# TensorE's order written out by hand, the first keys projected in two banks, and the first queries taken ahead of the second lot

## Chip, cores and metric

One Trainium2 chip, all eight NeuronCores, one launch. Each core computes a quarter of the rows of one of the two sequences and needs nothing from the others. The metric is the device time of the slowest core in microseconds (us).

## What is computed

A transformer layer with attention and a dense branch side by side: batch 2, 1024 positions, width 128, 16 heads of width 8, causal mask.

```python
xn = layernorm(x)
Q, K, V = heads(xn @ WQ), heads(xn @ WK), heads(xn @ WV)
score = einsum('bhqd,bhkd->bhqk', Q, K) / sqrt(8) + mask
score = exp(score - max(score)); score /= sum(score)
attn = (score @ V).transpose(0, 2, 1, 3).reshape(B, S, E) @ WO
dense = bf16(fp8(xn) @ fp8(kernel)) + bias
return x + attn + dense
```

## The kernel before

Core (b, share) takes the queries share, share + 4, share + 8, ... of sequence b: 256 queries, in eight strips of 32, against all 1024 keys, in eight tiles of 128. Tokens come in three chunks: its own 256 queries, the first 512 keys, the second 512 keys; `LOTS` puts the first two chunks in one lot, the third in another.

**The start.** VectorE takes the statistics of a lot, ScalarE the deviation (`take_std`), VectorE its reciprocal (`take_rstd`) and the normalised tiles (`normalise`, `normalise_tile`). TensorE turns them (`turn_x`), ScalarE copies them (`take_xnT`), TensorE projects them (`project`) to a PSUM bank (`proj`) and ScalarE copies that to `qk` (`take_qk`). The projected queries and keys are cut into three bf16 parts: ScalarE rounds (`cut_part`), POOL subtracts (`take_rest`, `take_low`). Transfers (`spread_queries`, `spread_keys`) put the parts on the partitions of `qt` and `kr`, where later matmuls of bf16 read them. Ten transfers of keys are on SP's queue, two on ScalarE's.

**Maxima.** The 16 heads go in four groups of four. For each group, ten banks of maxima (`A_BANKS`, written "bank g.i": bank i of group g) give the scores of all strips against their keys, in the other orientation: queries on partitions, so that VectorE takes the maximum along the free axis (`take_max`, lines 578 and 582). A bank is four matmuls, one of each head, of 64 rows by 32 columns of the array (line 735); heads 0 and 1 use one half of the rows, heads 2 and 3 the other, and the halves change places from one bank to the next (`half_of`). Banks on the diagonal get the mask by four more matmuls (line 741). Group 0 doesn't wait for the transfers: it reads `q_first` (the queries times a pattern of heads, line 562) and `qk` in fp32. Groups 1 to 3 read `qt` and `kr`. The banks lie in a ring of three PSUM banks, which they share with the turns: an operation waits until the one three before it has been taken off (`wait_bank`). After the tenth bank VectorE joins the halves and cuts the maxima into three bf16 parts (`join_max`, `take_max_rest`, `take_max_low`, lines 591 to 601). `turn_max` (T; lines 752 and 760) puts them beside the queries; ScalarE (VectorE for the last group) copies the result to `qz`.

**Steps.** A group has five steps over the key tiles. `scores` (S; lines 792 and 798) makes scores minus maxima for four heads into one of two pairs of PSUM banks; ScalarE takes the exponential of up to 1024 columns (line 498) into `probs`, a ring of `P_RING` buffers; `values` (V; line 811) multiplies with the values and a column of ones. After a group's last V, ScalarE copies the sums (`take_out`), `turn_out` (O; line 770) turns them, VectorE divides. `project_v` (line 682) makes the values' projections v0 and v1, `dense_product` (D) the dense branch, from operands that POOL quantises in the background.

**Order.** Each engine works through its instructions in order. TensorE's order is the list `PLAN`. `plan()` builds it: group 0's ten banks, then the banks of groups 1 to 3 one by one, with a step put in after the m-th bank as `STEP_AFTER` says, its V two steps behind (`PV_LAG`); x2 (the second turning of x), p2 (the projection of the second keys), v0 and v1 are put in by the loop at the end of the TensorE program, after banks 0.1, 0.2, 0.7 and 0.9. ScalarE and VectorE go through `PLAN` and `UNITS` for their side of it, in the same order. In letters (A a bank, x, p, v as above):

```
AAxApAAAAAvAAvAATAAAASAASAASVAAAASVAATSVAASVAAVSAASVOAASVAATSVAASVAAVSDSVOTSVSVSVVSSVOSVSVVVO
```

Of the kernel before, what the change touches and what calls it, by code (L numbers as in the profile page):

```python
# [63 lines left out]
S_RING = 2  # L64
A_RING = 3
A_BANK = 4
P_RING = 4

PV_LAG = 2

STEP_AFTER = [6, 8, 10, 14, 16, 18, 20, 22, 24, 26, 28, 30, 31, 32, 32, 34, 34, 34, 34, 34]
TURN_AFTER = [2, 16, 26, 32]
DENSE_AFTER = 30

OUT_LAG = 0

TURN_ON_ACT = (0, 1, 2)

# [50 lines left out]

def plan():

    ops = [("A", 0, i) for i in range(len(A_BANKS))]
    turned, steps, total, banks = 0, 0, NG * NSTEP, (NG - 1) * len(A_BANKS)
    m = 0
    while m < banks or steps < total:

        while turned < NG and m == TURN_AFTER[turned]:
            ops.append(("turn", turned))
            turned += 1
        while steps < total and m >= STEP_AFTER[steps]:
            values = [("values", steps - PV_LAG)] if steps >= PV_LAG else []
            g, k = divmod(steps - PV_LAG, NSTEP)

            ops += values + [("scores", steps)] if k == NSTEP - 1 else [("scores", steps)] + values
            if k == OUT_LAG and g > 0:
                ops.append(("turn out", g - 1))  # L150
            steps += 1
        if m == DENSE_AFTER:
            ops.append(("dense", 0))
        if m < banks:
            ops.append(("A", m // len(A_BANKS) + 1, m % len(A_BANKS)))
        m += 1
    for n in range(total - PV_LAG, total):
        ops.append(("values", n))
    return ops + [("turn out", NG - 1)]


PLAN = plan()
UNITS = [op for op in PLAN if op[0] not in ("scores", "values")]
UNIT_AT = {unit: u for u, unit in enumerate(UNITS)}

FREED = [sum(unit[0] != "turn" for unit in UNITS[:u + 1]) for u in range(len(UNITS))]
# [2 lines left out]
def layer_kernel(nc, xk, xq, w_in, wf, s_in, s_k, bias, consts_in, bits_in, out):  # L169
    ctx = ExitStack()  # L170
    with ctx:
# [3 lines left out]
        def sem(name):  # L175
            return ctx.enter_context(nc.semaphore(name))
# [54 lines left out]
        ps_out = ps[:, 7, 0:SQ]  # L231

        TURN_BANKS = [0, 1, 2]
        Q_BANK, K_BANKS, V_BANKS = 3, [0, 1], [7, 3]
        ps_y, ps_attT = ps[:, 0:QT, 0:D], ps[:, QT:2 * QT, 0:128]

        x_loaded = [sem(f"x_loaded{n}") for n in range(len(CHUNKS))]
# [18 lines left out]
        turned = sem("turned")  # L256
        xnT_ready = sem("xnT_ready")
        projected = sem("projected")
        qk_ready = sem("qk_ready")
        v_ready = sem("v_ready")  # L260
        v_copied = sem("v_copied")
        q_first_ready = sem("q_first_ready")
        part_ready = [sem(f"part_ready{p}") for p in range(NP)]
        rest_ready = sem("rest_ready")
# [30 lines left out]
        def proj(n):  # L295
            return ps[:, ([Q_BANK] + K_BANKS)[n], 0:CHUNKS[n][1] * 128]
# [13 lines left out]
            for i in Q_TERMS[p]:  # L310
                eng.dma_start(qt[i:128:8, :, :].rearrange("p a t -> p (a t)"), parts[:, p, 0:SQ]).then_inc(q_loaded, 16)

        def spread_keys(eng, p, n):

            eng.wait_ge(part_ready[p], n + 2)
            for i in K_TERMS[p]:
                eng.dma_start(kr[i:128:8, n, :, :].rearrange("p a t -> p (a t)"), parts[:, p, CUTS[n + 1]]
                              ).then_inc(k_loaded[n], 16)

# [9 lines left out]
        @block.sync  # L329
        def _(sp):  # L330

            load_x(sp, 0, xq)
            sp.dma_start(consts[:], consts_in).then_inc(consts_loaded, 16)
            load_x(sp, 2, xk[1])
            for n, w in enumerate((s_in, s_k)):
                sp.dma_start(scales[:, n:n + 1], w.rearrange("(a n) -> a n", a=1).broadcast_to([128, 1])).then_inc(f_loaded, 16)
            sp.dma_start(bias_sb[:], bias.rearrange("(a n) -> a n", a=1).broadcast_to([128, D])).then_inc(f_loaded, 16)
            sp.dma_start(wf_sb[:], wf).then_inc(f_loaded, 16)

            sp.wait_ge(qt_zero, 1)
            spread_queries(sp, 0)
            sp.wait_ge(rows_set, 1)
            spread_keys(sp, 0, 0)
            spread_keys(sp, 1, 0)
            spread_queries(sp, 2)
            spread_keys(sp, 2, 0)
            spread_keys(sp, 0, 1)
            spread_keys(sp, 2, 1)  # L350

            sp.wait_ge(y_done, QT)
            sp.dma_start(out.rearrange("(t p) d -> p t d", p=128), y[:]).then_inc(stored, 16)
            sp.wait_ge(stored, 16)
# [72 lines left out]
        def _(act):  # L427
# [19 lines left out]

            def take_qk(n):
                act.wait_ge(projected, n + 1)
                act.activation(qk[:, CUTS[n]], proj(n), ACT.Copy).then_inc(qk_ready, 1)  # L450

            def cut_part(p, n):

                if p == 0:
                    act.wait_ge(qk_ready, n + 1)
                else:
                    act.wait_ge(rest_ready, n + 1)
                act.activation(parts[:, p, CUTS[n]], (qk, rest)[p][:, CUTS[n]], ACT.Copy).then_inc(part_ready[p], 1)  # L458
# [6 lines left out]
            take_std(0)  # L465
            take_xnT(0)
            take_xnT(1)
            take_std(1)
            take_qk(0)
            cut_part(0, 0)  # L470
            take_qk(1)
            cut_part(0, 1)
# [4 lines left out]
            cut_part(1, 1)  # L477
            take_qk(2)
            cut_part(0, 2)
            cut_part(1, 2)  # L480
            spread_keys(act, 1, 1)
            act.wait_ge(vr_set, 2)
# [34 lines left out]
        def _(dve):  # L517
# [36 lines left out]
            take_moments(1)  # L554


            take_rstd(1)
            normalise(1, LOTS[1][0:2])
            dve.wait_ge(consts_loaded, 16)
            dve.wait_ge(qk_ready, 1)  # L560
            for a in range(J // 2):
                last = dve.tensor_scalar(q_first[:, a, :], qk[:, 0:SQ], const("heads")[:, a:a + 1], None, ALU.mult)  # L562
            last.then_inc(q_first_ready, 1)
            normalise(1, LOTS[1][2:])


            dve.wait_ge(f_loaded, 64)
# [84 lines left out]
        def _(pe):  # L652
# [16 lines left out]
            def project(n):  # L669

                first, tiles = CHUNKS[n]
                pe.wait_ge(w_loaded[0], 16)
                pe.wait_ge(xnT_ready, n + 1)
                pe.matmul(proj(n), w_sb[:, min(n, 1), :],  # L674
                          xnT[:, first * 128:(first + tiles) * 128], start=True, stop=True).then_inc(projected, 1)

            def project_v(n):

# [30 lines left out]
            def max_scores(g, i):  # L709
# [3 lines left out]
                if g == 0:  # L713
                    pe.wait_ge(q_first_ready, 1)
                    pe.wait_ge(qk_ready, 2 if i < SECOND_HALF else 3)
                elif g == 1 and i in (0, SECOND_HALF):
                    wait_rows(i // SECOND_HALF)
                pieces = A_BANKS[i]
# [107 lines left out]
            for op in PLAN:  # L826
                if op[0] == "A":
                    max_scores(op[1], op[2])
                    if op == ("A", 0, 1):
                        turn_x(2)  # L830
                    if op == ("A", 0, 2):
                        project(2)
                    if op == ("A", 0, SECOND_HALF + 1):
                        project_v(0)
                    if op == ("A", 0, len(A_BANKS) - 1):
                        project_v(1)
                elif op[0] == "turn":
                    turn_max(op[1])
                elif op[0] == "dense":
                    dense_product()  # L840
                elif op[0] == "turn out":
                    turn_out(op[1])
                elif op[0] == "scores":
                    scores(op[1])
                else:
                    values(op[1])
# [76 lines left out]
```

## Time and profile before

| | before |
|---|---|
| median of three runs | 66.04 us (65.99 to 66.43) |
| profiled execution | 66.01 us |
| span of its slowest core, first to last instruction | 64.4 us (cores: 63.2 to 64.4) |
| TensorE busy | 52.2 us (81%) |
| VectorE busy | 39.0 us (61%) |
| ScalarE busy | 32.5 us (50%) |
| GpSimd busy | 28.9 us (45%) |
| chain that ended last | PE 53%, DVE 22%, issue 11%, DMA 6%, ACT 2% |

The profile takes the slowest core of one execution. PE is TensorE's matmuls, PEld its weight loads, DVE is VectorE, ACT ScalarE, POOL GpSimd, SP the engine that only issues transfers; SPq and ACTq are the queues. The busy share is a mean over stages with different limits, so it doesn't say what bounds a stage; the order of time and the waits do.

### The profile page before, as it was taken

What the parts mean: (1) busy time and instruction counts of PE and PEld (TensorE: products, weight loads), DVE (VectorE), ACT (ScalarE), POOL (GpSimd) and SP (SyncE); (2) the same over time, 40 slices, a digit from 0 to 9 for tenths busy, and PEclk for the clock granted to TensorE, in tenths of its full rate; (3) what the DMA queues carried; (4) which work ended last, traced back from release to release, by engine and by line L of the source; (5) the groups of instructions that cost most, each with busy time, mean ns of one, the idle gap of its engine ahead of it and who ended that gap; (6) DMA issues with size and microseconds to landing.
All of it is one profiled execution on the core that took longest, in us unless ns stands there. A gap on an engine that the chain in (4) does not pass through costs nothing.

```text
span 64.4 us, 2545 instructions; the slowest of 8 cores (63.2 to 64.4 us)
## 1 busy us (share of the span) xinstructions
PE 52.2 (81%) x950; PEld 27.2 (42%) x950; DVE 39.0 (61%) x117; ACT 32.5 (50%) x49; POOL 28.9 (45%) x43
## 2 busy tenths in 40 slices
PE   0999598199969995799787999798989999994530
PEld 0333062042216882348145565335456657451310
DVE  2509695967286368999699298997467700320230
ACT  0180128826433309648623669462649689982300
POOL 4996220582764878777958798800000400000000
PEclk9999999999999999999999999999999999999955
DMA  0797510047763890000000000000000000000002
GB/s 0 120 230 179 142 30 13 16 112 186 207 164 85 228 238 3 5 10 0 0 15 0 0 10 0 0 0 10 0 0 10 5 0 10 0 0 0 10 0 82
DMA packets 4460, 3.41 MB, mean 53 GB/s; under 512 B 992, under 2 KB 4192, under 8 KB 4448
## 3 DMA queue, kind: packets, MB, share of 16 engines
q1 hardware_dynamic: 3296, 2.23, 14.3%
q10 hardware_dynamic: 1152, 1.02, 5.9%
q8 instruction: 8, 0.13, 0.9%
q14 instruction: 4, 0.03, 0.2%
HBM read 1.15 MB, written 0.13 MB: 20 GB/s over the span
## 4 chain that ended last, share of the span: by engine, by line
PE 53%; DVE 22%; issue 11%; DMA 6%; ACT 2%; DVEq 1%; ACTq 0%
PE ps L735 16%; PE ps L811 14%; PE ps L792 8%; DVE half_max L582 6%; DMA xs<-xq 6%; DVE stats L529 3%; PE ps L741 2%; DVE xn L302 2%; PE ps L770 2%; PE ps L752 2%; PE ps L682 2%; PE ps L674 2%; DVE q_first L562 2%; DVE moments L535 1%; PE ps L856 1%
## 5 line engine op out<-in xcount | busy, mean ns | idle before, releaser
L582 DVE TENSOR_REDUCE half_max<-ps 128x1 f32<-128x512 f32 (+1 forms) x32 | 19.4, 648 | 5.6 <-PE ps L741 4.3
L498 ACT ACTIVATE probs<-ps 128x1024 f32<-128x1024 f32 (+1 forms) x20 | 18.2, 937 | 6.6 <-PE ps L798 6.5
L811 PE MATMUL ps<-probs,vr 128*32 128x256 f32 (+7 forms) x256 | 11.6, 293 | 0.0
L735 PE MATMUL ps<-kr,qt 64*32 64x512 bf16 (+3 forms) x144 | 8.8, 330 | 1.6 <-DVE half_max L582 1.3
L735 PE MATMUL ps<-qk,q_first 64*32 64x512 f32 (+3 forms) x96 | 7.0, 490 | 1.8 <-DVE q_first L562 1.3
L792 PE MATMUL ps<-qz,kr 64*128 64x256 bf16 (+7 forms) x128 | 7.6, 225 | 0.1
L656 PE MATMUL ps<-idle 128*128 128x512 bf16 x14 | 5.7, 591 | 1.6 <-DVE idle L518 1.6
L741 PE MATMUL ps<-bits 64*32 64x128 bf16 x128 | 5.9, 216 | 0.2 <-issue 0.2
L735 PEld LDWEIGHTS ps<-kr,qt 64*32 64x32 bf16 x144 | 3.0, 89 | 6.6 <-issue 6.3
L578 DVE TENSOR_REDUCE half_max<-ps 128x2 f32<-128x256 f32 (+1 forms) x8 | 4.2, 558 | 2.0 <-PE ps L741 1.9
L811 PEld LDWEIGHTS ps<-probs,vr 128*32 128x32 f32 x256 | 4.7, 109 | 1.7 <-issue 0.3
L401 POOL TENSOR_TENSOR rest<-qk,parts 128x512 f32<-128x512 f32 (+1 forms) x3 | 3.2, 1058 | 4.8 <-ACT parts L458 4.8
L634 DVE RECIPROCAL sums_inverse<-ps 128x8 f32<-128x8 f32 x4 | 0.8, 204 | 6.9 <-PE ps L770 6.8
L792 PEld LDWEIGHTS ps<-qz,kr 64*128 64x128 bf16 x128 | 3.2, 94 | 4.0 <-issue 3.6
L423 POOL TENSOR_TENSOR dense_bias<-dense,bias_sb 128x256 bf16<-128x256 bf16 x1 | 0.7, 671 | 8.4 <-DVE dense L629 8.4
L798 PE MATMUL ps<-bits 64*128 64x64 bf16 x64 | 4.2, 189 | 0.0
L735 PEld LDWEIGHTS ps<-qk,q_first 64*32 64x32 f32 x96 | 2.2, 105 | 4.8 <-issue 4.5
L656 PEld LDWEIGHTS ps<-idle 128*128 128x128 bf16 x14 | 1.9, 141 | 4.9 <-issue 4.9
L405 POOL TENSOR_TENSOR parts<-rest,parts 128x512 bf16<-128x512 f32 (+1 forms) x3 | 3.0, 997 | 2.1 <-ACT parts L458 2.1
L741 PEld LDWEIGHTS ps<-bits 64*32 64x32 bf16 x128 | 3.3, 92 | 1.2 <-issue 1.0
L360 POOL MEMSET kr<- 128x4096 f32 x1 | 3.5, 3511 | 0.4 <-POOLq L860 0.4
L529 DVE BATCH_NORM_STATS2 stats<-xs 128x6 f32<-128x128 f32 x10 | 2.1, 276 | 2.3 <-DMA xs<-xq 2.3
(78 smaller groups left out, 74.2 us busy)
## 6 DMA issues: line engine op xcount, KB each, us to landing
kr<-parts SPq DMA_DIRECT2D x10, 128.0 KB, 3.1
xs<-xk ACTq DMA_DIRECT2D x1, 256.0 KB, 3.9
w_sb<-w_in ACTq DMA_DIRECT2D x2, 128.0 KB, 4.9
xs<-xk SPq DMA_DIRECT2D x1, 256.0 KB, 5.7
qt<-parts SPq DMA_DIRECT2D x4, 64.0 KB, 2.0
kr<-parts ACTq DMA_DIRECT2D x2, 128.0 KB, 3.4
xs<-xq SPq DMA_DIRECT2D x1, 128.0 KB, 3.7
qt<-parts ACTq DMA_DIRECT2D x2, 64.0 KB, 2.7
```

The source lines that it names most:

```text
L360: pool.memset(kr[:].rearrange("p n a t -> p (n a t)").bitcast(fp32), BF16_ONES).then_inc(rows_set, 1)
L401: pool.tensor_tensor(rest[:, CUTS[n]], qk[:, CUTS[n]], parts[:, 0, CUTS[n]], ALU.subtract).then_inc(rest_ready, 1)
L498: act.activation(probs[:, n % P_RING, :].rearrange("p (b c) -> p b c", b=2)[:, :, 0:used], ps_scores[:, n % S_RING, :, 0:used], ACT.Exp, s ...
L529: last = dve.bn_stats(stats[:, t, :], xs[:, t, :])
L578: return dve.tensor_reduce(flat[:, ends[0]:ends[1] + 1:ends[1] - ends[0]], bank[:, 0:2 * 128 * pieces[0][3]].rearrange("p (u k) -> p u k", ...
L582: last = dve.tensor_reduce(flat[:, at:at + 1], bank[:, col:col + 128 * tiles], AX.X, ALU.max, negate=True)
L656: pe.matmul(ps[:, 7, :], idle[:, 0:128], idle[:], start=True, stop=True)
L735: last = pe.matmul(bank[STRIP * n:STRIP * (n + 1), col:col + tiles * 128], queries, keys, start=(m == 0), stop=not masked and m == len(pie ...
L741: last = pe.matmul(bank[STRIP * n:STRIP * (n + 1), col:col + 128], strip_eye[rows, 0:STRIP], mask[rows, :], start=False, stop=col == maske ...
L792: pe.matmul(banks[:, h, at:at + width(t)], tile_keys(2 * g + a, t)[rows], qz[rows, 2 * g + a, STRIP * t:SQ], start=(at == 0), stop=False, ...
L798: last = pe.matmul(banks[:, h, col:col + 2 * width(t)].rearrange("p (a q) -> p a q", a=2)[:, :, 0:STRIP], mask[rows, :], strip_eye[rows, 0 ...
L811: last = pe.matmul(ps_out[32 * j:32 * j + 32, STRIP * t:SQ], vr[:, t, VC * (J * g + j):VC * (J * g + j) + VW], probs[:, n % P_RING, at:at ...
```

## The change

`plan()` and its tables give way to a string, `ORDER`, that names every operation of TensorE from the first bank on, x2, p2, v0 and v1 included. In letters, the order before is the line above; the new one is in the diff. Probs get six buffers. The projection of the first 512 keys is done as two matmuls of 256 columns into two PSUM banks: the first half is copied by ScalarE as before, the second by VectorE. ScalarE takes the queries' projection ahead of the second lot's deviation; VectorE makes `q_first` ahead of that lot's reciprocal, and normalises its four tiles in one go. Two of the three transfers of the second keys' first part go from SP's queue to ScalarE's.

```diff
-P_RING = 4
-PV_LAG = 2
-STEP_AFTER = [6, 8, 10, 14, 16, 18, 20, 22, 24, 26, 28, 30, 31, 32, 32, 34, 34, 34, 34, 34]
-TURN_AFTER = [2, 16, 26, 32]
-DENSE_AFTER = 30
-OUT_LAG = 0
+P_RING = 6
+ORDER = (
+    "AAxAApAAAAAAvAAvATAAAASAASASAAVSAVSAVAAVTAVAASASAAVSASAVAVATS"
+    "AVSAASVAASSVVTOSOSVSDVVSSVVSVOVVO"
+)
 def plan():
...
-        while steps < total and m >= STEP_AFTER[steps]:
-            values = [("values", steps - PV_LAG)] if steps >= PV_LAG else []
...
+    for c in ORDER:
+        n = count.get(c, 0)
+        count[c] = n + 1
+        ops.append(("A", *divmod(n, len(A_BANKS))) if c == "A" else (names[c], n))
+    return ops
...
-        Q_BANK, K_BANKS, V_BANKS = 3, [0, 1], [7, 3]
+        Q_BANK, K_BANKS, K_HALF_BANK, V_BANKS = 3, [0, 1], 6, [7, 3]
...
-            spread_keys(sp, 0, 1)
+            spread_keys(sp, 0, 1, [2])
...
             def take_qk(n):
                 act.wait_ge(projected, n + 1)
-                act.activation(qk[:, CUTS[n]], proj(n), ACT.Copy).then_inc(qk_ready, 1)
+                if n == 1:
+                    act.activation(qk[:, CUTS[1]][:, 0:C // 2], proj(1)[:, 0:C // 2], ACT.Copy).then_inc(qk_ready, 1)
+                else:
+                    act.activation(qk[:, CUTS[n]], proj(n), ACT.Copy).then_inc(qk_ready, 1)
...
                 if p == 0:
                     act.wait_ge(qk_ready, n + 1)
+                    if n == 1:
+                        act.wait_ge(qk_half_ready, 1)
...
+            take_qk(0)
             take_std(1)
-            take_qk(0)
             cut_part(0, 0)
...
             cut_part(0, 2)
+            spread_keys(act, 0, 1, [0, 1])
             cut_part(1, 2)
...
-            take_rstd(1)
-            normalise(1, LOTS[1][0:2])
             dve.wait_ge(consts_loaded, 16)
             dve.wait_ge(qk_ready, 1)
             for a in range(J // 2):
                 last = dve.tensor_scalar(q_first[:, a, :], qk[:, 0:SQ], const("heads")[:, a:a + 1], None, ALU.mult)
             last.then_inc(q_first_ready, 1)
-            normalise(1, LOTS[1][2:])
+            take_rstd(1)
+            dve.wait_ge(half_projected, 1)
+            dve.tensor_copy(qk[:, CUTS[1]][:, C // 2:], ps[:, K_HALF_BANK, 0:C // 2]).then_inc(qk_half_ready, 1)
+            normalise(1, LOTS[1])
...
+                turned_x = xnT[:, first * 128:(first + tiles) * 128]
+                if n == 1:
+                    pe.matmul(proj(n)[:, 0:C // 2], w_sb[:, 1, :], turned_x[:, 0:C // 2], start=True, stop=True).then_inc(projected, 1)
+                    pe.matmul(ps[:, K_HALF_BANK, 0:C // 2], w_sb[:, 1, :], turned_x[:, C // 2:], start=True, stop=True
+                              ).then_inc(half_projected, 1)
...
                 if g == 0:
                     pe.wait_ge(q_first_ready, 1)
                     pe.wait_ge(qk_ready, 2 if i < SECOND_HALF else 3)
+                    pe.wait_ge(qk_half_ready, 1)
...
-                    if op == ("A", 0, 1):
-                        turn_x(2)
-                    if op == ("A", 0, 2):
-                        project(2)
-                    if op == ("A", 0, SECOND_HALF + 1):
-                        project_v(0)
-                    if op == ("A", 0, len(A_BANKS) - 1):
-                        project_v(1)
+                elif op[0] == "turn x":
+                    turn_x(2)
+                elif op[0] == "project":
+                    project(2)
+                elif op[0] == "project v":
+                    project_v(op[1])
```

## Rows read from the trace of the kernel before

**Rows 1.** The cores' spans and mean granted clock: the slowest.

```profile
core 3: 64.4 us, clock 0.976
```

**Rows 2.** Stretches: us, busy PE, PEld, DVE, ACT, POOL (instructions), granted clock, DMA, GB/s.

```profile
27.80:50.70 22.90, 20.70 (x536) 11.68 (x534) 18.07 (x47) 13.98 (x17) 11.73 (x19) 1.00 0.01 3
50.70:58.20 7.50, 7.38 (x190) 4.37 (x188) 1.71 (x7) 6.13 (x8) 0.28 (x1) 1.00 0.01 3
```

**Rows 3.** TensorE's waits, 24 to 58.3 us: us in total, times, longest.

```profile
PE ps L735 <- DVE half_max L582: 1.3, 3, 0.7
PE ps L752 <- DVE half_max L582: 0.7, 2, 0.4
PE ps L760 <- DVE max_parts L601: 0.7, 1, 0.7
PE ps L741 <- issue: 0.2, 1, 0.2
```

**Rows 4.** Order of time before the first maximum: start, us, instruction, [idle before <-releaser].

```profile
10.39 1.10 PE L674 MATMUL ps<-xnT,w_sb 128*128 128x512 f32 x2 [0.24 <-ACT xnT L445]
10.54 0.36 ACT L450 ACTIVATE qk<-ps 128x256 f32<-128x256 f32 x1
...
11.54 1.02 DVE L562 TENSOR_SCALAR q_first<-qk,consts 128x256 f32<-128x256 f32 x2
11.56 0.85 POOL L401 TENSOR_TENSOR rest<-qk,parts 128x256 f32<-128x256 f32 x1 [3.06 <-ACT parts L458]
...
12.81 1.32 PE L735 MATMUL ps<-qk,q_first 64*32 64x512 f32 x16 [1.33 <-DVE q_first L562]
13.04 1.17 POOL L401 TENSOR_TENSOR rest<-qk,parts 128x512 f32<-128x512 f32 x1 [0.63 <-ACT parts L458]
...
14.22 1.27 DVE L582 TENSOR_REDUCE half_max<-ps 128x1 f32<-128x512 f32 x2
```

**Rows 5.** Line 562 alone: duration ns min/median/max, first and last start.

```profile
L562 DVE TENSOR_SCALAR q_first<-qk,consts x2: 349/554/760, 11.5 to 11.8; 128x256 f32<-128x256 f32 x2
```

**Rows 6.** TensorE in order of time: bank 0.2, p2, bank 0.6, v1.

```profile
14.66 1.06 PE L735 MATMUL ps<-qk,q_first 64*32 64x512 f32 x8
15.65 1.12 PE L674 MATMUL ps<-xnT,w_sb 128*128 128x512 f32 x2
...
18.96 1.12 PE L735 MATMUL ps<-qk,q_first 64*32 64x512 f32 x12 [0.49 <-DVE half_max L582]
...
22.99 1.16 PE L682 MATMUL ps<-w_sb,xnT 128*128 128x128 f32 x8
```

**Rows 7.** TensorE in order of time: bank 1.6; bank 2.3, S3; banks 3.0, 3.1, S7.

```profile
28.24 0.40 PE L735 MATMUL ps<-kr,qt 64*32 64x512 bf16 x4
...
32.44 0.40 PE L735 MATMUL ps<-kr,qt 64*32 64x512 bf16 x4 [0.74 <-DVE half_max L582]
32.77 0.40 PE L792 MATMUL ps<-qz,kr 64*128 64x96 bf16 x8
...
38.84 0.41 PE L735 MATMUL ps<-kr,qt 64*32 64x512 bf16 x8
39.18 0.40 PE L792 MATMUL ps<-qz,kr 64*128 64x64 bf16 x8
```

**Rows 8.** VectorE in order of time: joining group 0's maxima; four banks' maxima.

```profile
24.03 0.17 DVE L591 TENSOR_TENSOR neg_max<-half_max 128x8 f32<-128x8 f32 x1 [0.17 <-DVE half_max L578]
...
24.89 0.47 DVE L601 TENSOR_TENSOR max_parts<-max_rest,max_parts 128x8 bf16<-128x8 f32 x1
...
42.36 2.34 DVE L582 TENSOR_REDUCE half_max<-ps 128x1 f32<-128x512 f32 x4
```

**Rows 9.** Key transfers: issue on the two queues in order of time; us to landing.

```profile
17.92 4.20 SPq L317 DMA_DIRECT2D kr<-parts  x5
20.29 1.25 ACTq L317 DMA_DIRECT2D kr<-parts  x2
```

```profile
DMA to landing us min/median/max: 2.3/3.2/3.6
```

More of the change, by code:

```diff
@@ L66 @@
 A_BANK = 4
-P_RING = 4
-PV_LAG = 2
-STEP_AFTER = [6, 8, 10, 14, 16, 18, 20, 22, 24, 26, 28, 30, 31, 32, 32, 34, 34, 34, 34, 34]
-TURN_AFTER = [2, 16, 26, 32]
-DENSE_AFTER = 30
-OUT_LAG = 0
+P_RING = 6
+ORDER = (
+    "AAxAApAAAAAAvAAvATAAASAASASAAVSAVSAVAAVTAVAASASAAVSASAVAVATS"
+    "AVSAASVAASSVVTOSOSVSDVVSSVVSVOVVO"
+)
 TURN_ON_ACT = (0, 1, 2)
@@ L132, in plan @@
 def plan():
[L136 to L143, printed above, removed]
-        while steps < total and m >= STEP_AFTER[steps]:
-            values = [("values", steps - PV_LAG)] if steps >= PV_LAG else []
[L146 to L159, printed above, removed]
+    names = {"T": "turn", "S": "scores", "V": "values", "O": "turn out", "D": "dense", "x": "turn x", "p": "project", "v": "project v"}
+    count, ops = {}, []
+    for c in ORDER:
[3 more added lines that the diff above has]
+    return ops
 PLAN = plan()
-UNITS = [op for op in PLAN if op[0] not in ("scores", "values")]
+UNITS = [op for op in PLAN if op[0] in ("A", "turn", "turn out", "dense")]
 UNIT_AT = {unit: u for u, unit in enumerate(UNITS)}
@@ L258, in layer_kernel @@
         projected = sem("projected")
+        half_projected = sem("half_projected")
         qk_ready = sem("qk_ready")
@@ L261, in layer_kernel @@
         v_copied = sem("v_copied")
+        qk_half_ready = sem("qk_half_ready")
         q_first_ready = sem("q_first_ready")
@@ L311, in spread_queries, with spread_keys @@
                 eng.dma_start(qt[i:128:8, :, :].rearrange("p a t -> p (a t)"), parts[:, p, 0:SQ]).then_inc(q_loaded, 16)
-        def spread_keys(eng, p, n):
+        def spread_keys(eng, p, n, terms=None):
             eng.wait_ge(part_ready[p], n + 2)
-            for i in K_TERMS[p]:
+            for i in terms or K_TERMS[p]:
                 eng.dma_start(kr[i:128:8, n, :, :].rearrange("p a t -> p (a t)"), parts[:, p, CUTS[n + 1]]
@@ L673, in project @@
                 pe.wait_ge(xnT_ready, n + 1)
-                pe.matmul(proj(n), w_sb[:, min(n, 1), :],
-                          xnT[:, first * 128:(first + tiles) * 128], start=True, stop=True).then_inc(projected, 1)
+                turned_x = xnT[:, first * 128:(first + tiles) * 128]
[3 more added lines that the diff above has]
+                              ).then_inc(half_projected, 1)
+                else:
+                    pe.matmul(proj(n), w_sb[:, min(n, 1), :], turned_x, start=True, stop=True).then_inc(projected, 1)
             def project_v(n):
```

## The prediction

> **What bounds the kernel now.** I read four views in this order. The cores: the slowest spans 64.4 us [rows 1]; this execution took 66.01 us against a median of 66.04, so 1.6 us lie around the span and the sum is made against 66.01. Then the stretches: from the first scores step to the last values product TensorE is busy 20.70 of 22.90 us and 7.38 of 7.50, together 28.08 of 30.40, at full granted clock [rows 2]. So this part, half of the kernel, is TensorE's own work, and only 2.3 us of it are waits. TensorE's waits say for whom: nearly all for VectorE's maxima, before a bank (L735) and before a turn of the maxima (L752, L760), and 0.2 us of "issue" that no semaphore explains [rows 3]. Last the order of time ahead of that part: 12.8 us pass before the first bank, and the first scores step starts only at 27.8, where the first of the two stretches begins [rows 2, 4]. There is something to gain in two places: an earlier first scores step, and those 2.3 us.
>
> Bank g.i is bank i of group g's maxima; S, V, T, O are scores, values, turn, turn out; x2, p2, v0, v1 the second turning of x, the projection of the second keys and the two value projections.
>
> **Part 1, the first queries and keys.** Before, bank 0.0 started at 12.81, 0.25 after q_first ended at 12.56 [rows 4]. ScalarE wrote the queries from 10.54 to 10.90, behind the deviations of the second lot; without these it starts as soon as it is free, about 10.27, and VectorE starts q_first near 10.70. Of its two operations the quick one took 349 ns, the slow one 760 [rows 5]. The slow one ran while POOL subtracted (11.56 to 12.41) and ended 0.15 after it [rows 4]. Now both are issued before POOL has its input (about 11.25), so I take twice the quick one with their overlap: end 11.3; by the slow one it would be 11.7. The key projection, two passes from 10.39 to 11.49 [rows 4], keeps its total; the halves end near 11.05 and 11.5. ScalarE takes one half (about 0.36, as for the queries [rows 4]) by 11.45. VectorE copies the other behind it: no such copy is in the trace; the nearest rows are 0.36 for the same size on ScalarE [rows 4] and 0.68 for 512 columns in a maximum [rows 8], so 0.36 to 0.68, I take 0.45. It starts at 11.55 and ends at 12.0. Bank 0.0 then starts at 12.2 to 12.3: 0.55 earlier.
>
> **Part 2, until the last value projection.** This gain doesn't reach VectorE: four tiles are still to be normalised there and three small factors written, and these ended before at 14.22, when the first maximum began [rows 4]. The work is the same and starts 0.8 later for two tiles, but POOL's subtraction, which delayed the factors, ends a little earlier. I keep 14.22 (between 13.9 and 15.0). From there the new order is walked. Bank 0.3 now comes ahead of p2 and needs bank 0.0's PSUM: 14.95. It takes about 0.9 (the lone bank 0.2 took 0.99, 14.66 to 15.65), p2 another 1.05 (1.12 with the overlap of 0.07 between matmuls) [rows 6]: 16.9. Banks 0.4 to 0.6 follow 0.45 apart (two in a row took 1.32 [rows 4], one 0.9), the last at 17.8, when ScalarE has the second keys too. Before it was 18.96, with 0.49 of waiting for a maximum [rows 6]. Then each bank waits for the maximum three before it, at 0.6 us each [rows 8]: 0.7 at 18.35, 0.8 at 18.85, 0.9 at 19.7, done at 20.7. v0 (1.1), banks 1.0 and 1.1 (0.34 side by side), v1 (1.16 [rows 6]) end at 23.25 instead of 24.15 [rows 6]: 0.9 earlier. T0 no longer waits the 0.7 us [rows 3]: the last maximum of group 0 ends near 21.4 and its joining took 1.33 (24.03 to 25.36 [rows 8]), so 22.7. But S0 comes later than that: behind v1 ScalarE copies the values, loads the table of the exponential and writes the turned queries, and TensorE two banks that wait for these. S0 came 3.65 us after v1's end (24.15 to 27.8 [rows 2, 6]); one of the two banks, 0.45, now stands ahead of the wait, so 3.2: S0 at 26.45, 1.35 earlier.
>
> **Part 3, the keys' transfers.** Two transfers of the second keys go from SP's queue to ScalarE's. Two took ScalarE 1.25 us [rows 9]; they stand ahead of cut_part(1, 2), which waits anyway for POOL's subtraction of 1.17 [rows 4], and of take_v(0), which waits for v0: nothing is lost; without that cover 1.25. SP had them inside a row of five transfers in 4.20 us [rows 9], so its queue becomes shorter. The first of that five is the last that bank 1.0 needs, issued at 17.92; the longest landing is 3.6 us [rows 9], so 21.5, and bank 1.0 now wants it at 21.8. Spare: 0.3.
>
> **Part 4, from S0 on.** 72 operations before and after, the same ones. TensorE's price of the banks is what changes: 24 of them stand in 11 runs before, in 17 now, ten of these a single bank. A lone bank costs 0.33 (32.44 to 32.77), two side by side 0.34 (38.84 to 39.18), so splitting a pair costs a whole 0.33; but a bank that waits apart takes its 0.40 already (28.24) [rows 7]. Before, six runs were side by side and twelve banks lay one behind another: 6 x 0.36 + 12 x 0.37 = 6.6. Now 7 x 0.36 + 10 x 0.35 = 6.0 if every pair is side by side, 8.5 if none is. I take no change; the ends are -0.6 and +1.9. Waits: VectorE needs 0.585 for a bank (four in 2.34 [rows 8]), 5.9 us for a group at most, with some 0.6 for joining; TensorE's work is 28.08 / 4 = 7.0 for a group. Spread evenly, the maxima are covered; four banks in a row were not, and the fourth waited 0.74 [rows 7]. Only T3 comes right behind its last banks (two S at 0.40 [rows 7] and two V at some 0.6 each, about 2.0, against a last maximum, 0.6, and the joining, 1.33 [rows 8]). I leave 0.3 for such places and the 0.2 of issue: 28.1 + 0.5 = 28.6 instead of 30.4. Probs in six buffers instead of four add no instruction; they only let ScalarE run ahead. O0 and O1 move behind T3, where VectorE is idle.
>
> Sum: 1.35 + 1.8 = 3.15 earlier; the 6.2 us from the last values product to the end (58.2 to 64.4 [rows 1, 2]) stay. 66.0 - 3.2 = 62.8 us.
>
> **The rivals.**
> - A caught tile. The second lot's normalising now lies between POOL's two subtractions (about 11.3 to 12.1, and 1.17 us from about 12.85); its last tile is due near 12.9. If POOL is first, tile, x2 and the factors come near 14.0 and the maxima begin at 15.0: 0.8 later, and S0 with them: 63.6 us. For it speaks q_first's 760 ns [rows 5], against it that POOL's start depends on a chain just as long. The Trainium skill (SBUF — State Buffer, "Who interferes with whom") says that a VectorE tensor_scalar in a two-port mode and a GpSimd instruction exclude each other for the whole instruction, whichever issues first; by that rule the tile waits, and the slow q_first agrees.
> - Keys late. If the two moved transfers push the last of the first keys back by their own 0.84 each (4.20 / 5 [rows 9]), it lands at 23.2, bank 1.0 holds v1 behind it, and S0 is 1.4 later: 64.2 us. Against it: they start when the first keys are all but issued. The Trainium skill (DMA: Bandwidth & Descriptors, "Issuing engines are not separate DMA queues") says that transfers of all queues run on the same 16 engines and interleave; the trace alone can't show what a second queue does to these.
> - The waits stay. If the ten lone banks each wait 0.12 for VectorE, 1.2 us come back: 64.0 us. For it: every bank needs the maximum three units before; against it: 7.0 against 6.5 us for a group.
> - It doesn't do what it says: the same waits sit elsewhere and S0 stays behind the table of the exponential: 66.0 us.
> - Slower: lone banks. A bank is four matmuls of 64 rows by 32 columns that run together in 0.40 [rows 7]. If, between steps that use all columns, its two halves go one after the other, it costs 0.33 + 0.40 = 0.73; ten of them give 62.8 + 4.0 = 66.8 us. That is the point from which it decides. Against it: the bank just ahead of S3 came alone after its wait and took 0.33 [rows 7].
>
> **How the numbers follow.** Forecast 0.58; caught tile 0.13; keys late 0.08; waits stay 0.10; no effect 0.06; lone banks 0.05. About 1% (0.66 us) is what a measurement of this kernel can tell: faster 0.89, within 1% 0.06, slower 0.05. The forecast's own low end: maxima from 13.9, no wait left, pairs side by side: 62.8 - 0.3 - 0.5 - 0.6 = 61.4. The high end takes in the first three rivals and, if no pair runs side by side, 62.8 + 1.9 = 64.7.
>
> **What would show it.** Right: bank 0.0 at 12.2 to 12.4; q_first's two operations both near 350 ns; S0 between 26.0 and 26.8; TensorE idle under 0.8 us from S0 to the last values product, busy 28 us; lone banks 0.33 to 0.40 apart from the next step. Wrong: a POOL subtraction inside xn's row; TensorE waiting for a DMA before bank 1.0; waits for half_max over 1.5 us; busy time from S0 on above 29.5 us.

## The result and the profile after

The changed kernel takes 63.25 us (median of four runs, 63.04 to 63.46), the kernel before beside it 66.02 us (65.79 to 66.43): a ratio of 0.9575, 95% interval 0.9517 to 0.9632. The profiled execution took 63.33 us; its slowest core, core 0, spans 61.8 us (cores: 60.8 to 61.8), against [rows 1]. Ratios here and below leave disturbed runs out, so they need not equal the quotient of two medians, and where a profile has disturbed cores one of the others is shown. Predicted were 62.8 us, 61.4 to 64.7.

The stretches of the changed kernel, to be held against [rows 2] (columns as there): from the first scores step to the last values product, and from there to the end.

```profile
27.48:55.33 27.85, 27.77 (x722) 16.34 (x718) 19.20 (x52) 19.95 (x25) 12.57 (x20) 1.00 0.01 4
55.33:61.80 6.47, 2.03 (x8) 1.39 (x8) 1.32 (x6) 0.83 (x3) 0.00 (x0) 0.69 0.08 23
```

The part from S0 on went from 30.40 us to 27.85: 2.55 us, with waits of 0.08 instead of 2.3. Over the eight cores it takes 27.8 to 28.0 us with waits of 0.08 to 0.30; before, it took 30.2 to 30.7 with 2.1 to 2.6. That is nearly the whole gain. Not all of it is waits for maxima: about 0.55 us is a stop of TensorE in the kernel before, which experiment 1 brings out. S0 itself stands at 27.48 instead of 27.80, and even these 0.3 us are not the change's: the first turn of x, ahead of everything that the change touches, began that much earlier on this core. It is the first row of each of the next two fences, TensorE of before (core 3) and of after (core 0) in order of time. The later rows of after are bank 0.0, banks 0.2 and 0.3, bank 0.6, v1, bank 1.5 and S0:

```profile
8.05 0.61 PE L666 MATMUL ps<-consts,xn 128*128 128x128 f32 x2 [0.78 <-DVE xn L302]
```

```profile
7.74 0.61 PE L656 MATMUL ps<-consts,xn 128*128 128x128 f32 x2 [0.48 <-DVE xn L285]
...
11.86 1.41 PE L731 MATMUL ps<-qk,q_first 64*32 64x512 f32 x16 [0.68 <-DVE qk L553]
...
13.78 2.18 PE L731 MATMUL ps<-qk,q_first 64*32 64x512 f32 x16
...
17.96 1.06 PE L731 MATMUL ps<-qk,q_first 64*32 64x512 f32 x8
...
23.13 1.16 PE L677 MATMUL ps<-w_sb,xnT 128*128 128x128 f32 x8
...
27.13 0.34 PE L731 MATMUL ps<-kr,qt 64*32 64x384 bf16 x4 [1.03 <-ACT qz L497]
...
27.48 0.39 PE L788 MATMUL ps<-qz,kr 64*128 64x256 bf16 x4
```

Counted from the first turn ("after x" from here on), which takes the chance of the loads out:

| us after x | before | predicted | after |
|---|---|---|---|
| bank 0.0 starts | 4.76 | 4.2 | 4.12 |
| bank 0.6 starts | 10.91 | 9.75 | 10.22 |
| v1 ends | 16.10 | 15.2 | 16.55 |
| S0 starts | 19.75 | 18.4 | 19.74 |

The first bank came 0.64 us earlier, and by the first scores step all of it is gone. VectorE, POOL and ScalarE of after say where, in order of time:

```profile
10.43 0.62 DVE L549 TENSOR_SCALAR q_first<-qk,consts 128x256 f32<-128x256 f32 x2 [0.49 <-ACT qk L436]
...
11.29 0.42 DVE L553 COPY qk<-ps 128x256 f32<-128x256 f32 x1 [0.15 <-PE ps L667]
11.63 1.11 DVE L285 TENSOR_SCALAR xn<-xs,moments,rstd 128x128 f32<-128x128 f32 x4
...
12.91 0.86 DVE L560 TENSOR_SCALAR half_inverse<-inverse 128x2 f32<-128x2 f32 x1
...
13.76 0.68 DVE L572 TENSOR_REDUCE half_max<-ps 128x1 f32<-128x512 f32 x1
...
18.18 1.75 DVE L572 TENSOR_REDUCE half_max<-ps 128x1 f32<-128x512 f32 x3 [1.40 <-PE ps L737]
```

```profile
12.57 1.18 POOL L384 TENSOR_TENSOR rest<-qk,parts 128x512 f32<-128x512 f32 x1 [0.93 <-ACT parts L446]
```

```profile
24.38 0.60 ACT L450 ACTIVATE vr<-ps 128x512 f32<-128x512 f32 x1 [0.83 <-PE ps L677]
25.00 1.28 ACT L475 ACT_TABLE_LOAD   x1
...
26.41 0.58 ACT L497 ACTIVATE qz<-ps 128x512 bf16<-128x512 f32 x1
```

The maxima begin 6.02 after x instead of 6.17. Banks 0.2 and 0.3 end at 13.78 + 2.18 = 15.96, and a lone bank takes 1.06, so bank 0.3 started at 14.90, though the maximum that frees its PSUM bank was done at 13.76 + 0.68 = 14.44. At the end of the start ScalarE copies v1, loads its table for 1.28 us, and only then writes the queries that bank 1.5 waits 1.03 us for. Theory from here: the order alone brings the gain; the new start brings nothing, because TensorE's own waiting for semaphores and ScalarE's table load stand between it and S0.

### The profile page after: what moved, and what is told of

It reads as the page before. It is cut to its first block, busy times and chain, and to the rows that moved or that the text cites. A ratio compares the mean times of both kernels' runs of the same rounds, so it can differ in the third digit from the quotient of the medians.

```text
span 61.8 us, 2560 instructions; the slowest of 8 cores (60.8 to 61.8 us)
## 1 busy us (share of the span) xinstructions
PE 52.7 (85%) x952; PEld 28.3 (46%) x952; DVE 39.2 (63%) x118; ACT 31.9 (52%) x49; POOL 28.7 (46%) x43
## 3 DMA queue, kind: packets, MB, share of 16 engines
q10 hardware_dynamic: 1440, 1.28, 7.8%
## 4 chain that ended last, share of the span: by engine, by line
PE 70%; DVE 8%; issue 6%; DMA 6%; ACT 5%; DVEq 0%; ACTq 0%
PE ps L731 21%; PE ps L807 17%; PE ps L788 11%; DMA xs<-xq 6%; PE ps L677 4%; PE ps L737 3%; PE ps L766 2%; PE ps L656 2%; PE ps L850 2%; DVE stats L518 2%; DVE xn L285 2%; PE ps L670 2%; PE ps L748 2%; PE ps L794 2%; PE ps L756 1%
## 5 line engine op out<-in xcount | busy, mean ns | idle before, releaser
L572 DVE TENSOR_REDUCE half_max<-ps 128x1 f32<-128x512 f32 (+1 forms) x32 | 20.0, 652 | 5.4 <-PE ps L737 4.4
L487 ACT ACTIVATE probs<-ps 128x1024 f32<-128x1024 f32 (+1 forms) x20 | 17.9, 937 | 4.0 <-PE ps L794 3.8
L807 PE MATMUL ps<-probs,vr 128*32 128x224 f32 (+7 forms) x256 | 11.3, 292 | 0.0
L731 PE MATMUL ps<-kr,qt 64*32 64x512 bf16 (+3 forms) x144 | 9.3, 331 | 1.1 <-ACT qz L497 1.0
L731 PE MATMUL ps<-qk,q_first 64*32 64x512 f32 (+3 forms) x96 | 7.8, 490 | 1.0 <-DVE qk L553 0.7
L497 ACT ACTIVATE qz<-ps 128x512 bf16<-128x512 f32 x3 | 1.8, 591 | 3.4 <-PE ps L756 3.4
```

Source lines behind the costliest of these rows:

```text
L487: act.activation(probs[:, n % P_RING, :].rearrange("p (b c) -> p b c", b=2)[:, :, 0:used], ps_scores[:, n % S_RING, :, 0:used], ACT.Exp, s ...
L572: last = dve.tensor_reduce(flat[:, at:at + 1], bank[:, col:col + 128 * tiles], AX.X, ALU.max, negate=True)
L731: last = pe.matmul(bank[STRIP * n:STRIP * (n + 1), col:col + tiles * 128], queries, keys, start=(m == 0), stop=not masked and m == len(pie ...
L807: last = pe.matmul(ps_out[32 * j:32 * j + 32, STRIP * t:SQ], vr[:, t, VC * (J * g + j):VC * (J * g + j) + VW], probs[:, n % P_RING, at:at ...
```

## The experiments

**1. The start alone: the changed kernel with the order of before.**

```diff
-    "AAxAApAAAAAAvAAvATAAASAASASAAVSAVSAVAAVTAVAASASAAVSASAVAVATS"
-    "AVSAASVAASSVVTOSOSVSDVVSSVVSVOVVO"
+    "AAxApAAAAAvAAvAATAAAASAASAASVAAAASVAATSVAASVAAVSAASVOAASVAAT"
+    "SVAASVAAVSDSVOTSVSVSVVSSVOSVSVVVO"
```

> The changed kernel with TensorE's order of the kernel before: the start, the two key halves and the moved transfers alone. Theory A (the order takes away TensorE's waits for maxima, the start gives little): TensorE's waits from S0 on stay at about 2.3 us, bank 0.0 comes 0.64 us earlier after the first turn of x than before, and since v0 and v1 stand where they stood, S0 is 0.5 to 0.6 us earlier: 65.4 us. Theory B (the gain comes from the start): 64 us or less, S0 more than 1 us earlier. Theory C (the start is lost behind VectorE's maxima anyway): 66.0 us.

Measured: 65.63 us, ratio 0.989 (0.9852 to 0.9927). TensorE's waits, core 5, its slowest (us in total, times, longest):

```profile
PE ps L731 <- DVE half_max L572: 1.9, 4, 0.7
...
PE ps L670 <- ACT xnT L428: 1.3, 1, 1.3
...
PE ps L748 <- DVE half_max L572: 0.7, 2, 0.4
...
PE ps L756 <- DVE max_parts L591: 0.4, 1, 0.4
```

The waits for VectorE in [rows 3] are all there. A new one of 0.3 to 1.5 us comes before p2 on five cores; p2 stands ahead of bank 0.3 in the old order, and the copy of the last turned x now lies behind transfers that ScalarE issues. S0 is at 19.0 to 20.8 after x (19.7 before), so the 0.5 to 0.6 us that theory A gave the start did not come. The 0.7 us by which this kernel beats the one before lie behind S0; the part from there on, core 0:

```profile
26.52:56.37 29.85, 27.72 (x723) 15.94 (x718) 19.75 (x54) 20.11 (x25) 12.03 (x19) 1.00 0.01 3
```

That is 0.55 us less than before with the same order. Nearly all of it lies at one place of the kernel before, where TensorE stops inside a mask, waiting for no semaphore that the trace shows (the "issue" of [rows 3]), and the banks around it no longer run side by side; core 3:

```profile
46.78 0.22 PE L741 MATMUL ps<-bits 64*32 64x128 bf16 x2
47.20 0.29 PE L741 MATMUL ps<-bits 64*32 64x128 bf16 x6 [0.20 <-issue]
```

All eight cores of the profile of before stop at this same place; no core of any other profile of this study stops inside a mask. Neither the old order alone brings it (this experiment has that order) nor the old start alone (experiment 2), nor four probs buffers (experiment 4); what it is stays open. So of the 2.55 us about 0.55 is this stop, and the order is worth about 2.0 (29.85 to 27.85).

**2. The order alone: the kernel before with the new list and six probs buffers.** `plan()`, P_RING and the loop at the end of TensorE's program are those of the change; bank 0.0's operands, ScalarE's and VectorE's order and the transfers are those of before. It ran twice, the second time beside the changed kernel.

> The kernel before with the new order and six probs buffers, the start and the transfers as before. Theory A: TensorE's idle time from S0 to the last values product falls from 2.3 us to under 0.3 us, S0 is 0.1 to 0.6 us later than in the changed kernel: 63.4 to 63.9 us. Theory B: the order gives less than 1 us, 65 us or more.

> The new order, six probs buffers and the plan from the string, with the start and the transfers of before. Theory: 0.956 to 0.963 and within 0.5% of the changed kernel. Rival: 0.5% to 1% above it.

> The changed kernel once more, beside the new order alone, to tell what the changes of the start add to it. Theory (the start brings nothing, as S0 stands at 19.75 with it and 19.61 with the order alone): equal to the order alone within 0.5%, both near 0.96. Rival (it brings a few tenths): 0.5% to 1% below the order alone.

Measured: 64.01 us, ratio 0.9629 (0.9592 to 0.9666), then 64.21 us, 0.9636 (0.9553 to 0.9719), beside the changed kernel's 63.61 us, 0.9572 (0.9509 to 0.9636). Core 0 of the second run, first turn, bank 0.0 and S0 in order of time, then the part from S0 on:

```profile
7.40 0.59 PE L647 MATMUL ps<-consts,xn 128*128 128x128 f32 x2
...
12.14 0.63 PE L716 MATMUL ps<-qk,q_first 64*32 64x512 f32 x4 [1.32 <-DVE q_first L543]
...
26.99 0.39 PE L773 MATMUL ps<-qz,kr 64*128 64x256 bf16 x4
```

```profile
26.99:54.81 27.82, 27.73 (x722) 16.31 (x718) 19.16 (x52) 19.95 (x25) 12.60 (x20) 1.00 0.01 4
```

Bank 0.0 is at 4.74 after x, as before the change, yet S0 is at 19.59, 0.15 ahead of the changed kernel's where 0.1 to 0.6 behind was expected, and the rest takes the same 27.8. So the new start isn't needed for what the trace shows; the stop of before is gone here too. The 0.6% by which the changed kernel was ahead in both comparisons is the rival's number, but lies inside the intervals: neither 0.6% nor nothing is shown.

**3. The table load ahead of the values' copies**, where ScalarE waits for v0.

```diff
             spread_keys(act, 1, 1)
+            act.activation(warm[:], eps[:], ACT.Exp).then_inc(table_loaded, 1)
             act.wait_ge(vr_set, 2)
             take_v(0)
             take_v(1)
-            act.activation(warm[:], eps[:], ACT.Exp).then_inc(table_loaded, 1)
```

> The changed kernel with the table of the exponential loaded ahead of the copies of the values, while ScalarE waits for v0. Theory A' (in the changed kernel S0 waits for v1, its copy, 1.28 us of table load and the turned queries, and for nothing else): ScalarE writes the turned queries as soon as T0 is through, 1.0 to 1.1 us earlier, TensorE's 1.04 us of idle time before bank 1.5 falls under 0.1, S0 and the end come 1.0 us earlier: 62.2 us. Rival D (T0 or the maxima of group 0 hold S0): under 0.3 us, 63.0 us. Rival E (S0 comes earlier, but VectorE's maxima then can't follow and TensorE waits for them later): S0 1 us earlier, end less than 0.5 us earlier, 62.8 us.

Measured: 62.81 us, ratio 0.9467 (0.9425 to 0.951). ScalarE and TensorE of its slowest core, core 2, in order of time (first turn at 7.98):

```profile
21.99 1.28 ACT L471 ACT_TABLE_LOAD   x1 [1.30 <-issue]
...
25.75 0.60 ACT L496 ACTIVATE qz<-ps 128x512 bf16<-128x512 f32 x1 [0.52 <-PE ps L755]
```

```profile
26.84 0.39 PE L787 MATMUL ps<-qz,kr 64*128 64x256 bf16 x4
```

The load now lies in idle time, the wait before bank 1.5 is gone, and S0 is at 18.9 after x (18.6 to 18.9 on all cores): 0.9 to 1.2 us earlier. In time it is 0.7 us (0.9467 against 0.9575, the intervals apart) where 1.0 was expected.

**4. Four probs buffers instead of six** (P_RING = 4).

> The changed kernel with four probs buffers instead of six. Theory A: no exponential waits for a buffer, since no S runs more than three steps ahead of the V that frees it in the new order; 63.2 us, the same idle time. Theory C (the two further buffers let ScalarE run ahead and carry part of the gain): 63.8 us or more, with ScalarE waiting for values.

Measured: 63.42 us, ratio 0.9574 (0.9545 to 0.9603), the part from S0 on 27.82 us. The two more buffers bring nothing.

**5. Four banks in a row again**, twice: banks 2.1 to 2.4 ahead of T1, banks 3.1 to 3.4 ahead of T2.

```diff
-    "...ASAAVSAVSAVAAVTAVAASASAAVSASAVAVATS"
+    "...ASAAVSVSVAAAAVTAVAASASAAVSSVVAAAATS"
```

> The changed kernel with its banks collected into four in a row at two places, once ahead of V3 and T1 (banks 2.1 to 2.4) and once ahead of T2 (3.1 to 3.4); the order of S, V, T and O is untouched. Theory A (the even spacing is what takes the waits away): at each place the fourth bank waits about 0.7 us for the maximum three before it and the turn some 0.4, about 2 us of waits in all and as much at the end: 64.2 to 65.3 us. Rival F (the late turns out and the order of S and V carry the gain, the spacing little): 63.2 to 63.5 us, waits for maxima under 0.5 us.

Measured: 65.6 us, ratio 0.9913 (0.9849 to 0.9976). Core 2, the part from S0 on, and TensorE's waits:

```profile
27.15:56.95 29.80, 27.32 (x722) 16.32 (x718) 18.82 (x52) 19.85 (x25) 12.56 (x20) 1.00 0.01 4
```

```profile
PE ps L731 <- DVE half_max L572: 1.7, 3, 0.7
...
PE ps L807 <- ACT probs L487: 0.5, 1, 0.5
PE ps L748 <- DVE half_max L572: 0.4, 1, 0.4
```

Two such rows cost 1.95 us (29.80 against 27.85), nearly all of the 2.0 that the order brought; they undo six of its ten lone banks. TensorE's own work is 0.45 less (27.32 against 27.77): banks in a row share their time, and spreading them has this price. The waits that it saves are five times as much.

**6. The turns out earlier:** O0 behind V5 and S7, O1 behind V10, about where they were before the change.

```diff
-    "...SASAVAVATSAVSAASVAASSVVTOSOSVSDVVSSVVSVOVVO"
+    "...SOASAVAVATSAVSAASVAASSVOVTSSVSDVVSSVVSVOVVO"
```

> The changed kernel with O0 and O1 back where they stood (behind V5 and V10). Theory A: the same work for TensorE, 0.4 us for each, only earlier; VectorE divides 0.5 us between maxima and has the room: within 0.2 us of the changed kernel, 63.2 us. Rival F: VectorE's maxima are held up by 0.5 us at each and TensorE waits: 63.8 us or more.

Measured: 64.75 us, ratio 0.9771 (0.9557 to 0.9984, so its size is not settled by the time). Core 5, the part from S0 on, and a wait that is new on core 3, its slowest:

```profile
27.05:55.73 28.68, 27.81 (x722) 16.28 (x718) 19.04 (x52) 20.06 (x25) 12.42 (x20) 1.00 0.01 3
```

```profile
PE ps L731 <- DVE att L627: 0.4, 1, 0.4
```

The part from S0 on is 0.83 us longer, nearly all of it one wait, of S15, the first scores step of the last group. On core 3 a bank waits for VectorE's division too. VectorE's copy of the last turned queries and S15, of core 5 here and then of the changed kernel's core 0:

```profile
48.54 0.69 DVE L309 CAST qz<-ps 128x512 bf16<-128x512 f32 x1 [0.20 <-PE ps L756]
```

```profile
49.48 0.39 PE L788 MATMUL ps<-qz,kr 64*128 64x256 bf16 x4 [0.81 <-ACT probs L487]
```

```profile
48.05 0.69 DVE L309 CAST qz<-ps 128x512 bf16<-128x512 f32 x1 [0.69 <-PE ps L756]
```

```profile
48.99 0.39 PE L788 MATMUL ps<-qz,kr 64*128 64x256 bf16 x4
```

The row of S15 names ScalarE's exponentials, but the last of these before it is S14's, and with two pairs of PSUM banks S15 needs only S13's, which had ended at 47.96. What S15 does need is qz: it starts 0.25 us after the copy ends, on all cores of both profiles. While T3's result is copied, TensorE has only what stands between T3 and S15 in the list. In the changed kernel that is S14 and, at 0.4 us each, O0 and O1; here it is S14 alone, and TensorE waits for the copy. Where they stand does matter; the expectation of 0.2 us at most missed.

**7. Fewer waits on TensorE:** experiment 3, and the banks of group 0 wait once for what can't become untrue again.

```diff
-                if g == 0:
+                if (g, i) == (0, 0):
                     pe.wait_ge(q_first_ready, 1)
-                    pe.wait_ge(qk_ready, 2 if i < SECOND_HALF else 3)
+                    pe.wait_ge(qk_ready, 2)
                     pe.wait_ge(qk_half_ready, 1)
+                elif (g, i) == (0, SECOND_HALF):
+                    pe.wait_ge(qk_ready, 3)
```

> The early table load, and the banks of group 0 without the waits that an earlier bank has already passed (in the changed kernel each of the ten has four, one of them new). Theory G (TensorE's sequencer spends about 0.11 us on each of these, one after the other, and only when it is already late: bank 0.3 starts 0.47 us after the maximum that frees its PSUM, bank 0.7 the same): bank 0.3 comes 0.3 us earlier, v1 0.4 to 0.6, S0 and the end as much earlier than with the early table alone: 62.0 to 62.2 us. Rival H (these waits are hidden by the matmuls in flight): the same as with the early table alone, 62.5 us.

Measured: 62.56 us, ratio 0.9448 (0.9348 to 0.9549). Core 1 (first turn at 7.28): the first maximum, banks 0.2 and 0.3, and S0.

```profile
13.30 0.68 DVE L571 TENSOR_REDUCE half_max<-ps 128x1 f32<-128x512 f32 x1
```

```profile
13.01 2.18 PE L732 MATMUL ps<-qk,q_first 64*32 64x512 f32 x16
...
25.12 0.40 PE L789 MATMUL ps<-qz,kr 64*128 64x256 bf16 x4
```

Here the maxima begin 6.02 after x as in the changed kernel, but bank 0.3 starts at 13.01 + 2.18 - 1.06 = 14.13, 0.15 after its maximum instead of 0.46. Three waits fewer stand ahead of it: 0.3 / 3 = 0.1 us each, though all three had long been met. The first two banks say the same. With no met wait ahead of bank 0.1 they take 1.09 us here; with two of them before the change 1.32 [rows 4], with three in the changed kernel 1.41:

```profile
11.40 1.09 PE L732 MATMUL ps<-qk,q_first 64*32 64x512 f32 x16 [0.68 <-DVE qk L552]
```

Bank by bank this adds up, and v1 ends 0.83 us earlier (at 15.72 after x), S0 at 17.84. That is core 1; on cores 0, 3, 4 and 6 a new wait appears ahead of bank 1.0, here core 0:

```profile
PE ps L732 <- DMA kr<-parts: 0.6, 1, 0.6
```

```profile
DMA to landing us min/median/max: 2.3/3.0/5.1
```

The second row is of all twelve key transfers of core 0: the longest took 5.1 us from issue to landing; it is the last of the first keys. In the changed kernel the longest on that core took 3.6. Core 3 is alike (5.2). On cores 4 and 6 that transfer took only 3.2 and 3.0 us, but was issued late, at 11.3 and 12.0 after x instead of 9.5, behind an issue that held SP for 1.6 and 2.0 us. So the rival "keys late" comes true as soon as bank 1.0 comes earlier, by two ways, and S0 is at 18.2 to 18.9 on these cores. Half the cores lose the gain so, and the time does not show it: 0.9448 against 0.9467 in experiment 3, the intervals overlapping.

**8. p2 ahead of bank 0.3:** experiment 7 with "AAxApAA" for "AAxAApA".

> As e7_few_waits, with p2 ahead of bank 0.3 as in the kernel before. Theory I (bank 0.3 between p2 and a maximum costs a lone bank's 1.06 us, and in a row with 0.4 and 0.5 0.45): v1, S0 and the end 0.4 to 0.6 us earlier than e7: 61.6 us. Rival J (p2 then waits for ScalarE, which is busy with issuing transfers before it copies the second turned lot, as with the order of before): the same or later than e7, with up to 1.2 us of waiting at p2 on some cores.

Measured: 63.13 us, ratio 0.9548 (0.9464 to 0.9632). Core 5, its slowest: TensorE's wait, and ScalarE in order of time.

```profile
PE ps L669 <- ACT xnT L428: 1.2, 1, 1.2
```

```profile
13.00 2.09 ACTq L294 DMA_DIRECT2D qt<-parts  x2
15.19 0.60 ACT L428 ACTIVATE xnT<-ps 128x512 f32<-128x512 f32 x1 [2.27 <-issue]
```

ScalarE issues two transfers of queries ahead of the copy, and issuing alone took 2.09 us; p2 waits. Bank 0.3 ahead of p2 covers this, so that place in the new order isn't wasted. p2 waits 0.4 to 1.3 us on five cores, and S0 is at 18.0 to 19.2 after x against 17.8 to 18.9; the intervals of the two times overlap.

**9 and 10. The two moved transfers back on SP's queue**, in the changed kernel and in experiment 7.

```diff
-            spread_keys(sp, 0, 1, [2])
+            spread_keys(sp, 0, 1)
...
-            spread_keys(act, 0, 1, [0, 1])
```

> The changed kernel with the two moved transfers (second keys, first part) back on SP's queue, as before the change; all else as changed. Theory (the moved transfers cost and bring nothing while bank 1.0 comes late): ratio within 0.005 of the changed kernel's, the last of the first keys lands when it did or up to 0.3 us earlier, and S0 keeps its place behind the table load, 19.75 after the first turn. Rival (the transfers are needed on ScalarE's queue): the last keys of the second half land later than the banks 1.6 to 1.9 want them, and T1 and what follows come up to 1 us later.

> The kernel with the table load ahead and one set of waits for group 0, with the two moved transfers back on SP's queue. Theory keys late (ScalarE's two transfers, now issued earlier, push the last of the first keys back): no wait for kr before bank 1.0 on any core, S0 at 17.9 after the first turn on all of them, ratio 0.935 to 0.942. Rival (SP's own queue is what holds that transfer): some cores still wait up to 1 us for it, ratio 0.942 to 0.950, as with the transfers on ScalarE's queue.

Measured: 63.56 us, ratio 0.955 (0.9471 to 0.9629) in the changed kernel: no difference. In experiment 7: 62.22 us (61.99 to 62.97), ratio 0.9354 (0.9283 to 0.9425), against 0.9448 with the transfers on ScalarE's queue; the intervals overlap, so the trace has to say it. Core 0 of experiment 10, its key transfers and the part from S0 on (first turn at 7.30):

```profile
DMA to landing us min/median/max: 2.3/2.6/3.6
```

```profile
25.47:53.23 27.76, 27.67 (x722) 16.24 (x718) 19.07 (x53) 19.95 (x25) 13.34 (x21) 1.00 0.01 4
```

The longest landing is back at 3.6 us on this core, and only core 7 still waits for keys (0.5 us) instead of four; there the last of the first keys was issued at 12.55 after x, behind an issue that held SP for 2.45 us. On all cores that transfer took 2.3 to 3.2 us (3.0 to 5.2 in experiment 7), but it was often issued later and landed 12.5 to 14.9 after x, against 12.7 to 15.0. So that the two transfers on ScalarE's queue delayed it fits cores 0 and 3; for the others it isn't shown. S0 is at 18.2 after x on six cores, where the theory asked for 17.9 on all: qz starts 0.38 us after its bank is ready, with no work on ScalarE between, and why stays open. This version has the lowest median of the study and beats both kernels; that it beats experiment 7 isn't shown.

## Why the prediction was right, and where it wasn't

**The total** was 0.45 us above the forecast and inside the range, but two terms missed in opposite ways. Of the 3.15 us in the sum, 1.35 were to come ahead of S0 and 1.8 behind it; it came to 0 and 2.55 (0.55 of it the stop, which no term had), with 0.3 from the earlier first turn and 0.27 lost at the end, both chances of the cores compared. That the two misses nearly cancel is luck.

**Part 1** held. q_first's two operations took 0.62 us together, overlapped, the copy of the half 0.42 (0.45 taken), bank 0.0 came 0.64 earlier (0.55). POOL no longer holds up q_first, as in [rows 5]. It does hold up another: half_inverse, two elements a partition, took 0.86 us, and ended 0.02 after POOL's subtraction, at 13.77 and 13.75; on a core where no subtraction ran beside it, it took 0.17 (core 1 of the second run of experiment 2). The Trainium skill (SBUF — State Buffer, "Who interferes with whom") says that a tensor_scalar in a two-port mode and a GpSimd instruction exclude each other for the whole instruction; these rows agree.

**Part 2 failed**, at the walk from bank 0.3 to v1. "3.2" from v1's end to S0 was right (23.13 + 1.16 = 24.29 to 27.48: 3.19). But v1 ended at 16.55 after x instead of the 15.2 forecast, later than before the change (the new order has banks 1.0 and 1.1 ahead of it, 0.34): this is the whole 1.35. The walk let each bank start when its maximum ended. Each bank of group 0 has several semaphore waits ahead of it, one more since the change, and each costs TensorE 0.1 us where a bank is due at once; taking the needless ones away gave 0.83 of the 1.35 back (experiment 7). The other 0.5 lies between bank 0.4's start and the end of its maximum: the walk took 1.45 (16.9 to 18.35), the trace has 1.92 (16.95, and the row at 18.18, whose first maximum ends at 18.87), and 1.92 again in experiment 7. The page of before had another lever in it: the table load behind v1, named in the working as part of the 3.65 but left there. Moved into idle time, it brings S0 0.9 to 1.2 us forward, and the time 0.7 (experiment 3).

**Part 3** held in its outcome: no core lists a wait for a key, with the transfers on either queue (experiment 9). Its spare of 0.3 was not what came: bank 1.0 started at 15.05 after x instead of 13.75, and the last of the first keys had landed by 12.2 to 13.8, 1.3 to 2.9 us ahead. At the time forecast for bank 1.0 the slowest landing would have left none, and when experiment 7 moved the bank forward, four cores waited.

**Part 4** had the mechanism right and the size too small. Waits went from 2.3 to 0.08 (at most 0.30 on another core) where 0.5 were kept; busy time fell by 0.3 where none was taken. That fall is no gift of the order: the old order with the new start has it (27.72 us, experiment 1) and so has the order alone (27.73, experiment 2). It belongs to the stop of before, as the banks around it lost their overlap. A lone bank is followed by the next step after 0.32 us, as taken (bank 2.1 and V1 of the changed kernel):

```profile
31.00 0.40 PE L731 MATMUL ps<-kr,qt 64*32 64x512 bf16 x4
31.32 0.65 PE L807 MATMUL ps<-probs,vr 128*32 128x32 f32 x16
```

That the even spacing is the cause was tested by undoing it (experiment 5: 1.95 us back). O0 and O1, costed at nothing, are worth some 0.8, as work for TensorE while T3's result is copied (experiment 6).

**The end** was taken over as 6.2 and took 6.47. The last projection is where: the granted clock was 0.50 in its stretch, the lower of the two levels, 0.55 before, and after the waits ahead of it it took 1.19 us (before: 0.87). The last row of TensorE of before, of after on core 0, and of after on core 3:

```profile
60.85 0.87 PE L856 MATMUL ps<-w_sb,attT 128*128 128x128 f32 x4 [0.26 <-ACT attT L514]
```

```profile
57.97 1.19 PE L850 MATMUL ps<-w_sb,attT 128*128 128x128 f32 x4 [0.39 <-ACT attT L503]
```

```profile
58.15 0.68 PE L850 MATMUL ps<-w_sb,attT 128*128 128x128 f32 x4 [0.40 <-ACT attT L503]
```

Core 0 is alone in this: the other seven cores of the same run end in 5.93 to 5.96 us, on core 3 at a granted clock of 0.73, and before the change the eight took 5.95 to 6.13. So the end isn't the change's; no run tested what sets it.

**The rivals.** A caught tile: no; the four tiles took 1.11 us, the last begun 0.18 ahead of POOL. The sign named for it, a POOL subtraction inside xn's row, did come (12.57 inside 11.63 to 12.74), without the cost. Keys late: not here, yes in experiment 7; on cores 0 and 3 with the cause that its working had, two more transfers beside the last of the first keys, on cores 4 and 6 with a late issue. The Trainium skill (DMA: Bandwidth & Descriptors, "Issuing engines are not separate DMA queues") says that transfers of all queues share the 16 engines and interleave; core 0's longest landing, 5.1 us against 3.6 with the two back on SP's queue, agrees with it. The waits stay: no, 0.08 to 0.30. No effect, given 0.06, was right in its half on S0, which did stay behind the table load. Lone banks: no; six of the ten together cost 0.45 us of TensorE's time (experiment 5). Of the signs of being right, S0 between 26.0 and 26.8 did not come (27.48); idle under 0.8 and busy 28 us did.

## What to carry to other kernels

Spread work whose consumer is slower per piece evenly between the long steps: four pieces in a row leave the producer waiting, even where the consumer is fast enough on average. Before moving work earlier in a start, follow the chain to the first step that pays: here a table load of 1.28 us stood at its end and took the gain, and moving that one line was worth more than the new start. On an engine that is due at once, count its semaphore waits, met ones too, and state each condition once. Before you believe the releaser that a row names, ask whether the instruction needs what it made. And hold a forecast against the trace term by term: a sum that comes out near can hide two misses.

## What the runs showed of the hardware

- A semaphore wait that is long met still costs TensorE about 0.1 us when it is next in turn (three fewer: bank 0.3 starts 0.15 instead of 0.46 after its maximum; banks 0.0 and 0.1 take 1.09 us with none between, 1.32 with two, 1.41 with three).
- An operation of two elements a partition on VectorE took 0.86 us beside a subtraction of POOL, and 0.17 without one.
- Issuing isn't free for an engine that also computes: two transfers held ScalarE for 2.09 us (experiment 8), 1.25 in [rows 9].
- With two transfers on ScalarE's queue beside it, the last of the first keys took 3.0 to 5.2 us from issue to landing on the eight cores (experiment 7), and 2.3 to 3.2 with these two back on SP's queue (experiment 10), where it was often issued later and so landed at about the same times (12.5 to 14.9 after x against 12.7 to 15.0).
- TensorE can stop inside a row of matmuls for a reason that no semaphore shows: in the kernel before at one place on all eight cores, 0.2 us on the slowest; the cause stays open.
